# The gate product of the output weights moves from GpSimd to VectorE, and the gate floors to later tiles

## The edit

`gate_wo` becomes an instruction of VectorE, issued behind phi of k in tile 7 (batch one) and tile 14 (batch two). The floors of `ga` come one per tile behind phi of k in tiles 5 and 6; the floors of `gb` move to tiles 9 and 10. The loop over batch two's tiles on VectorE gets shorter by the tiles that are now written out.

```diff
-            def gate_wo(b):                      # GpSimd
-                pool.wait_ge(wo_in, 16 * (b + 1))
-                pool.wait_ge(gates_ready, 2)
-                nc.gpsimd.tensor_tensor(wo_f[:], wo_f[:], mods[:, GA, b, :].unsqueeze(1).broadcast_to((P, KC, C)),
-                                        ALU.mult).then_inc(wo_gated, 1)
...
-                    if t == TB - 2:
-                        gate_wo(b)
                     add_k(i, False)
...
+            def gate_wo(b):                      # VectorE
+                dve.wait_ge(wo_in, 16 * (b + 1))
+                nc.vector.tensor_tensor(wo_f[:], wo_f[:], mods[:, GA, b, :].unsqueeze(1).broadcast_to((P, KC, C)),
+                                        ALU.mult).then_inc(wo_gated, 1)
+
-            def tile(i, b, d=None, row=None, gates=None):
+            def tile(i, b, d=None, row=None, gate=None, wo=None):
                 next_norm(i + 1, b)
-                if gates is not None:
-                    dve.wait_ge(mod_ready, B * (gates + GA + 1))
-                    floor_gate(B * gates, gates + GA, 0)
                 phi_k(i)
                 if row is not None:
                     mod_sums(d, row, range(B))
-                if gates is not None:
-                    floor_gate(B * gates + 1, gates + GA, 1)
+                if gate is not None:
+                    n, e = GA + gate // B, gate % B
+                    dve.wait_ge(mod_ready, B * (n + 1))
+                    floor_gate(gate, n, e)
+                if wo is not None:
+                    gate_wo(wo)
                 rest_of_hT(i + 1)
                 phi_q(i)
...
-            for g in range(2):
-                tile(TB - 3 + g, 0, gates=g)
+            tile(TB - 3, 0, gate=0)
+            tile(TB - 2, 0, gate=1)
...
-            tile(TB - 1, 1)
+            tile(TB - 1, 1, wo=0)
...
-            with dve.Fori(TB + 1, NT - 1) as i:
+            tile(TB + 1, 1, gate=2)
+            tile(TB + 2, 1, gate=3)
+            with dve.Fori(TB + 3, NT - 2) as i:
                 tile(i, 1)
+            tile(NT - 2, 1, wo=1)
```

## The program it belongs to

```python
mod = (_silu(L0_c) @ L0_wmod).reshape(L0_c.shape[0], 6, 1, -1)
sa, ca, ga, sb, cb, gb = (mod[:, 0], ..., mod[:, 5])
ga = (2 * (ga >= 0) - 1) * jnp.maximum(jnp.abs(ga), 0.25)
gb = (2 * (gb >= 0) - 1) * jnp.maximum(jnp.abs(gb), 0.25)
h = _layernorm(x) * (1 + ca) + sa
x = x + ga * attention(h, Wq, Wk, Wv, Wo)   # q, k = elu + 1; kv and the sum of k over all tokens of a batch
h = _layernorm(x) * (1 + cb) + sb
x = x + gb * experts(h, router_w, Wa, Wb)
```

## The kernel as it stood

| what | value |
|---|---|
| time, median of 3 | 477.52 us |
| span of the profiled execution | 475.6 us |
| TensorE busy | 447.3 us (94%) |
| VectorE busy | 336.0 us (71%) |
| GpSimd busy | 132.0 us (28%) |
| VectorE, h with rstd (L691), mean of 32 | 1042 ns |
| VectorE, low part of a 128x2048 weight (L700), median of 3 | 2285 ns |
| starts of the transposes of h in batch one | 67.49, 79.53, 94.41, 105.45 us |
| TensorE idle before the one at 94.41, ended by VectorE's h (L691) | 4.03 us |
| mean granted TensorE clock from 175 to 187 us | 0.72 |

### One profiled run, no edit

One profiled execution on the slowest core, in us unless ns is written; L12 is line 12 of the kernel. 1 busy time (PEld: TensorE's weight loads), 2 busy tenths in 40 slices (PEclk: granted clock), 3 DMA queues, 4 the chain that ended last, 5 costly groups with the idle time before them and its releaser, 6 DMA issues.

```text
span 475.6 us, 7302 instructions
## 1 busy us (share of the span) xinstructions
PE 447.3 (94%) x2208; PEld 358.7 (75%) x2208; DVE 336.0 (71%) x681; ACT 140.9 (30%) x301; POOL 132.0 (28%) x161
## 2 busy tenths in 40 slices
PE   4999998599999988995999999999999999999997
PEld 1677777486888876764778888888888888888886
DVE  6778888986335454689787787787878777876553
ACT  1735554224333331353022122202220221222110
POOL 0134444531453464234412012201220120122111
PEclk9999999999999997998999999999999999999999
DMA  7999000000200000420010110011011101100001
GB/s 289 388 387 352 1 0 0 0 1 8 83 0 0 0 0 0 140 82 17 29 45 1 44 44 22 22 44 44 3 42 44 44 1 44 44 23 38 8 23 45
DMA packets 14575, 28.52 MB, mean 60 GB/s; under 512 B 1120, under 2 KB 1376, under 8 KB 14560
## 3 DMA queue, kind: packets, MB, share of 16 engines
q1 hardware_dynamic: 14560, 28.34, 16.7%
HBM read 24.14 MB, written 4.19 MB: 60 GB/s over the span
## 4 chain that ended last, share of the span: by engine, by line
PE 77%; DVE 11%; POOL 5%; issue 3%; ACT 2%; DMA 1%; SPq 0%; POOLq 0%; DVEq 0%; ACTq 0%
PE bank L991 28%; PE bank L1120 7%; PE bank L1121 6%; PE bank L1137 5%; PE bank L1152 5%; PE bank L1146 5%; PE bank L1147 5%; PE bank L976 3%; DVE h L691 3%; PE bank L1159 3%; PE bank L1042 2%; POOL var_eps L333 2%; PE bank L1074 1%; PE bank L1127 1%; PE bank L1099 1%
## 5 line engine op out<-in xcount | busy, mean ns | idle before, releaser
L333 POOL TENSOR_SCALAR var_eps<-mean_var 128x1 f32<-128x1 f32 x32 | 17.0, 532 | 216.4 <-DVE mean_var L682 216.1
L991 PE MATMUL bank<-w_hi,hT_hi 128*128 128x512 f32 x192 | 57.4, 422 | 0.0
L1120 PE MATMUL bank<-wa_hi,hT_hi 128*128 128x512 f32 x128 | 54.5, 426 | 0.1
L991 PE MATMUL bank<-w_hi,hT_lo 128*128 128x512 f32 x192 | 52.1, 394 | 0.8 <-DVE hT_lo L696 0.8
L991 PE MATMUL bank<-w_lo,hT_hi 128*128 128x512 f32 x192 | 52.6, 396 | 0.1
L1121 PE MATMUL bank<-wa_lo,hT_hi 128*128 128x512 f32 x128 | 50.4, 394 | 0.0
L696 DVE TENSOR_TENSOR hT_lo<-bank,hT_hi 128x512 fp32r<-128x512 f32 x32 | 22.1, 690 | 39.2 <-ACT hT_hi L457 39.1
L1146 PE MATMUL bank<-wb_hi,sT_hi 128*128 128x512 f32 x120 | 46.7, 389 | 0.0
L1147 PE MATMUL bank<-wb_lo,sT_hi 128*128 128x512 f32 x120 | 46.7, 389 | 0.0
L691 DVE SCALAR_TENSOR_TENSOR h<-h,rstd,mods 128x512 f32<-128x512 f32 x32 | 33.3, 1042 | 17.0 <-POOL rstd L335 15.3
L991 PEld LDWEIGHTS bank<-w_lo,hT_hi 128*128 128x128 f32 x192 | 36.8, 192 | 8.7 <-DVE w_lo L700 0.5
(11 more groups left out here) (128 smaller groups left out, 860.3 us busy)
## 6 DMA issues: line engine op xcount, KB each, us to landing
xq<-x SPq DMA_DIRECT2D x18, 256.0 KB, 2.6
wmod_raw<-wmod SPq DMA_DIRECT2D x4, 1024.0 KB, 14.8
out<-xq SPq DMA_DIRECT2D x15, 256.0 KB, 2.0
wmod_raw<-wmod SPq DMA_DIRECT2D x4, 512.0 KB, 5.5
wo_f<-wo SPq DMA_DIRECT2D x2, 1024.0 KB, 10.2
wa_raw<-wa SPq DMA_DIRECT2D x1, 2048.0 KB, 16.6
xq<-x SPq DMA_DIRECT2D x1, 2048.0 KB, 19.1
wb_raw<-wb SPq DMA_DIRECT2D x1, 2048.0 KB, 9.1
```

What stands on the lines that cost most here:

```text
L333: nc.gpsimd.tensor_scalar(var_eps[:], mean_var[:, 1:2], LN_EPS, None, ALU.add).then_inc(var_ready, 1)
L991: last = mm(dst, part[:, cols(k)], w_of(k), start=(part is hi and w_of is w_hi_of and k == 0), stop=(part is passes[2][0] and w_of is pass ...
L1120: mm(up_ps[j][:], hT_hi[:, cols(k)], wa_hi[:, k, cols(j, C)], start=(k == 0), stop=False)
```

## On the chip

New time over old: 0.9723, so faster.

| what | before | after |
|---|---|---|
| time, median | 477.19 us (4 runs) | 463.83 us (4 runs, 463.64 to 464.22) |
| ratio after to before | | 0.9723 (95% interval 0.9708 to 0.9739) |
| span of the profiled execution (its own time after: 463.78 us) | 475.6 us | 461.9 us |

A forecast was written before the change was run, and what follows sets the result against it. TensorE was taken to bound the attention stage. Gains of 6.5 us (batch two) and 6.6 us (batch one), less 0.6 us for overruns, gave 477.5 - 13.1 + 0.6 = 465.0 us, range 461.5 to 469.5 us.

The forecast's parts named there:

- Batch two gives back 3.8 us of wait and 2.7 us of slow clock, 6.5 us.: Attention stage, batch two: TensorE's 3.8 us wait for h and 2.7 us at reduced clock come back, 6.5 us.
- Batch one gives back 6.6 us, of the same overlap and of the floors ahead of phi of k.: Batch one: transposes at 94.41 start near 89.1 and do not run slowly, 5.3 + 1.3 = 6.6 us gained.
- The product takes about 2.3 us on VectorE and is hidden behind phi of k.: VectorE after phi of k: one added product of about 2.3 us per batch fits the 3.8 us idle stretch.
- In three tiles the added work may overrun, 0.6 us in all.: GpSimd's expert-weight splits in the way: added VectorE work overruns 0 to 1 us per tile; 0.6 us taken off.
- A floor in tiles 9 and 10: VectorE, batch two, after phi of k: about 2.3 us plus 1 us stretching by GpSimd's sum; 3.3 fits in 3.8.
- The strongest way to the other side: VectorE waits for GpSimd in five tiles and h comes late in each.: VectorE's floors and products wait for GpSimd's sum and splits; h about 3 us late in five tiles, 479 us.

## Review

### Why the prediction was right

The prediction was 465.0 us; 463.83 us was measured, 13.36 us faster than before. The main cause: before the change, a 4.5 us gate product on GpSimd started in each batch just as VectorE began to apply rstd to h, and it held that instruction, 0.75 us in an undisturbed tile, for 4.9 us; TensorE waited for h and then ran at a reduced clock (granted 0.50 for 5 us in batch two). With a product that nobody needs put back at that place, and all else as after the change, the kernel took 475.53 us instead of 463.83, with h at 4.93 us again in both batches. The same product in tile 8, where VectorE sits idle, left the kernel at 464.40 us. So it is not GpSimd's load, nor a wait for the gated weights, but what VectorE has to run at that moment.

The steps, one by one:

- *Batch two gives back 3.8 us of wait and 2.7 us of slow clock, 6.5 us.* Measured 6.52 us between the transposes of tile 9 and the first transposes of the second stage. It held to the last digit because both terms were read as differences of starts in one trace, next to an undisturbed tile. In part that was luck: the wait is steady, the slow clock behind it is not. In the profiled execution with only the floors moved, a wait of 3.67 us in the same place was followed by the full clock, and batch two lost 3.9 us, not 6.5.
- *Batch one gives back 6.6 us, of the same overlap and of the floors ahead of phi of k.* Measured 6.82 us: by TensorE's starts 5.3 us came back between the transposes of tile 6 and tile 7 and 1.5 us behind them, where the prediction had 5.3 and 1.3. Its causes: with the floors left in their old tiles and only the product moved, the kernel took 466.44 us, so moving the floors is worth 2.6 us. In that kernel the low part of h came 0.8 us late in tile 5 and again in tile 6.
- *The product takes about 2.3 us on VectorE and is hidden behind phi of k.* It took 2.28 and 2.29 us, and 1.53 and 1.76 us of VectorE's idle time in front of the low part of h were left. VectorE had the start by a moment, and GpSimd's sum of k was held instead, 3.27 us against 1.30, at no cost.
- *In three tiles the added work may overrun, 0.6 us in all.* This term was too large: nothing was lost. It makes half of the 1.2 us by which the forecast lay above the result; the rest is 0.3 us of the median before and 0.3 us of the gains. The size behind it was wrong the other way. A floor in tiles 9 and 10 was put at 3.3 us, in an idle stretch of 3.8; it took 4.6 us (three of its four instructions 1.40, 0.98 and 1.65 us, where 0.43, 0.69 and 0.69 are the rule), as GpSimd's sum of k and its splits of the expert weights ran beside it. So it did overrun: the low part of h started 4.59 us after the tile's transposes, in an undisturbed tile 4.16. That it cost nothing was luck, for the prediction did not count what absorbed it: VectorE otherwise sits idle another 0.41 us in front of phi of q. h was done 0.46 us (tile 9) and 0.27 us (tile 10) before its transposes started, no later than in an undisturbed tile (0.26 us).
- *The strongest way to the other side: VectorE waits for GpSimd in five tiles and h comes late in each.* VectorE did wait, by some 2.2 us per floor in tiles 9 and 10 and about 1 us per floor in tiles 5 and 6, but in a stretch where TensorE did not need it yet.

The Trainium skill, page "SBUF — State Buffer", section "SBUF: two separate sides", describes a lock: a VectorE instruction with two SBUF inputs and a GpSimd instruction that reads SBUF cannot hold the shared ports at once, and neither can GpSimd and a VectorE instruction in a mode that uses two ports; the first has them to its end, and the other waits in full. The traces agree in both directions: h at 4.93 us beside GpSimd's product of 4.53 us, and GpSimd's sum of k at 3.27 us beside VectorE's product of 2.28 us. They agree on the exception as well: with the floors moved alone, the low part of h, which reads PSUM and SBUF, took its usual 0.69 us in the middle of GpSimd's product, and phi of q right behind it, with both operands in SBUF, took 2.47 us. On the two-port modes no run here decides: instructions with one SBUF operand were held too (a cast 1.27 us, a floor instruction 1.40 us), but no trace shows in which mode they ran.

### What to carry to other kernels

An instruction that is several times longer than its equals is a wait that the busy share hides: look for the engine whose long instruction ends when it does. Before moving work off GpSimd, or onto it, ask what VectorE runs beside it and who waits for that; the same product cost 6.5 us beside h and nothing in an idle stretch of VectorE. A wait of TensorE can cost more than its length: here 3.8 us of wait brought 2.7 us of slow matmuls behind it, though not in every execution. A small case is left in this kernel: h of tile 6 takes 1.70 us beside GpSimd's sum of k, and TensorE sits idle 1.34 us before it; by an estimate from 1.70 less 0.75 us, up to 0.9 us could be had there. It was not tried.

### What the runs showed of the hardware

An idle stretch of TensorE did not always lower its clock. In the profiled execution of the kernel with only the floors moved, 2.57 us of idle time were followed by a granted clock of 0.50 (the 1.2 GHz level), and 3.67 us of idle time, later in the same execution, by 1.00 (the 2.4 GHz level), as its windows show, the first behind the longer wait, the second behind the shorter (window, length, then the busy time of TensorE, its weight loads, VectorE, ScalarE and GpSimd with their instructions, granted clock, DMA share, GB/s):

```profile
177.50:180.30 2.80, 2.80 (x15) 2.37 (x16) 0.50 (x1) 0.00 (x0) 2.14 (x3) 1.00 0.00 0
101.00:103.80 2.80, 2.80 (x9) 2.42 (x10) 0.51 (x1) 0.00 (x0) 1.27 (x1) 0.50 0.00 0
```

With a useless product on GpSimd beside h, a wait of 3.67 us in the same place was followed by 0.50. The profiled execution of the kernel with only the floors moved was also its fastest (471.56 us), and its nine runs spread over 4.7 us, where the kernel after, with no such wait left from tile 6 to the end of the first stage, stayed within 0.6 us. That the spread comes from the clock in these places is possible, but was not shown: only one execution has a trace. The mean granted clock on record for the nine runs goes with it only in part: 0.986 in the three slowest, 0.988 or 0.989 in five others, but 0.985 in the run of 473.41 us. The 0.003 between them would be 1.4 us of some 470, by an estimate, and the spread is 4.7.

Two operands in SBUF are not needed for VectorE to be held. In the same kernel a cast with one SBUF operand, 0.17 us elsewhere, lasted 1.27 us, until 0.05 us after the end of GpSimd's sum of k (95.70 to 97.44 us); in the kernel after, the floor's TENSOR_SCALAR with one lasted 1.40 us beside such a sum, where 0.43 us is the rule.
